# Two layers of graph attention: layer 2's TensorE code without a loop, and parts of its opening moved ahead

## The chip, the cores and the metric

The kernel runs on one core of a Trainium2 chip. Five engines work side by side, each through its own list of instructions, and they wait for each other by semaphores: TensorE (PE) multiplies matrices, VectorE (DVE) and ScalarE (ACT) work elementwise, GpSimd (POOL) does little here, and SyncE (SP) starts the transfers between main memory and the core (DMA). The metric is the device time of one execution in microseconds.

## The reference

Two layers of attention over a graph of 4096 nodes with 128 features each; `adj` is a 4096 x 4096 matrix of int32, 0 or 1.

```python
h = jnp.maximum(_layernorm(x, axis=-1), 0.0)
x = x + gnn(h, inlayer2, adj, ...)                 # layer 1, one head
h = jnp.maximum(_layernorm(x, axis=-1), 0.0)
x = x + gat(h, adj, W1, b1, W2, b2, W3, b3, a)     # layer 2, two heads of 64
# layer 2:
W1h = (h @ W1.T + b1).reshape(n, HEADS, C)         # likewise W2h, W3h
s1 = jnp.einsum('nhc,hc->nh', W1h, a1)
s2 = jnp.einsum('nhc,hc->nh', W2h, a2)
e = jax.nn.leaky_relu(s1[:, None, :] + s2[None, :, :], ALPHA)
e = jnp.where(adj[:, :, None] == 1, e, NEG)
att = jax.nn.softmax(e, axis=1)
h_prime = jnp.einsum('ijh,jhc->ihc', att, W3h)
```

## The kernel before

A logit is s1 of the destination row plus s2 of the source row through a leaky ReLU, so its exponential is a product of a factor of the row and a factor of the source, with one pair of factors where the sum is positive and another where it is negative. The kernel therefore builds two 0/1 masks, one for each sign, and lets TensorE multiply them with values that the source's factors have already scaled. f1 below is s1, the destination's part; f2 is s2, the source's. A check on the range of the logits sets a flag; where it doesn't hold, each layer has a general path of its own behind a branch (`branch`), which these inputs don't take.

**Layer 1** (one head) goes over 8 blocks of 512 destination rows and, in each, over 8 units of four 128-row source tiles. Each engine runs block 0 ahead and blocks 1 to 7 in a loop (`run_core`, `tensor_core`).

**Layer 2** (two heads) goes over 4 blocks of 1024 destination rows (`WB`; `KW` = 8 tiles), each twice, once per head: eight passes p = 0 to 7 of 8 units g. In a unit,

- SP loads the adjacency, two raw tiles of 1 MB per unit in the first pass over a block (`load_wide`), into a ring of four buffers; a load waits until VectorE has read the buffer's last content (`edge_done`). The second head uses the same edges again.
- VectorE turns each raw tile into an int8 edge tile (`vector_edge1`, line 343) in a store that takes over the space of layer 1's `f1bc0` and `featT`. In pass 0 it makes the block's own 16 edge tiles, in later passes also those of the next block, eight a pass.
- ScalarE compares f1 of the 1024 rows, which lies in every partition (`f1row`), with f2 of the source tile and writes the sign (`scalar_signs1`, line 257), four sign tiles per unit; VectorE makes some of them in later passes.
- VectorE makes the two masks: edges and signs (line 370), then edges without the first mask (line 374), in `vector_unit1`.
- TensorE multiplies (`tensor_unit1`, line 394): 8 row tiles, 4 source tiles and 2 masks are 64 matmuls; unit 0 also puts the mean of the values into each bank (line 389, from `vmean`), 8 more in a pass.

At the end of a pass ScalarE copies the low half of the sums (`scalar_low1`, line 476), VectorE adds the high half (`vector_high1`, `acc`, line 488), which frees the banks for the next pass, and finishes the rows between its next masks. It opens each pass with a copy of the row factors (`vector_factors1`, line 481). On every engine pass 0 stands ahead of a loop of three iterations over b, each with pass 2b - 1 (head 1) and pass 2b (head 0), and pass 7 behind it. On TensorE that loop's body holds 16 units.

In pass 0 VectorE has work besides: for every unit it scales four value tiles by the source's factors (`vector_product`, line 742); ScalarE rounds the product to fp16 (`scalar_split`), and VectorE makes the low part of it (`vector_low`, line 750). Products run two units ahead (`LAG`).

**Between the layers**: the last block's sums leave the banks (lines 458 and 533), VectorE adds the result to `x` and normalises it (lines 580 to 612; GpSimd takes the root). TensorE transposes the normalised rows (`transposed`, line 1427), ScalarE copies them to `featT` (line 1073), and TensorE projects them in eight blocks of 512 rows to values, f1 and f2 (`project`, line 1437). `values1` (lines 1279 to 1286) adds the constants; blocks 0 and 1 of it run while GpSimd works for the last normalisation. Then f1 is put on every partition by way of main memory: VectorE copies it (`ft`, line 1325), TensorE transposes it, ScalarE copies it (`fT`), SP writes it out (line 982) and, when that has landed, loads it twice, once per head (`row_load`, line 938). Beside that VectorE finds the ranges (`vector_range`, `vector_max`) and prepares the factors (`vector_weights`, `vector_flag`, `vector_scale`), ScalarE takes the exponentials (lines 715 to 720). Behind the branch TensorE sums all 32 value tiles with a matrix of ones (`tensor_vsum`, line 772, 64 matmuls), from which ScalarE and VectorE make `vmean` (`scalar_vsum`, `vector_mean`); TensorE's first pass waits for it.

Of the kernel before, what the change touches and what calls it, by code (L numbers as in the profile page):

```python
# [14 lines left out]
N = 4096  # L15
D = 128
# [27 lines left out]
SIGN_LEAD = (1, 2)  # L44
ROWS_AT = (4, 12)
# [3 lines left out]
def gat_program(nc, x_d, adjT_d, adj_d, x2T_d, W_d, b_d, w12_d, b12_d,  # L49
                W1_d, W2_d, W3T_d, pb1_d, pb2_d, pb3_d, a_d, out_d):  # L50
    ctx = ExitStack()
    with ctx:
# [27 lines left out]
        vmean = sb("vmean", [P, 2, 2, 65], F16)  # L80
        tiny = sb("tiny", [P, P], BF16)
# [53 lines left out]
        ft = sb("ft", [P, 2, T])  # L135
        fT = sb("fT", [2 * T, P])
# [481 lines left out]
        def run_core(eng, first, unit, before, after, at, rest=lambda: None, end={}):  # L618
# [23 lines left out]
        def vector_range(link, L):  # L642
            H = L["H"]
            link(nc.vector.tensor_scalar(nfc[:, :, 0:2 * H], fc[:, :, 0:2 * H], -1.0, None, ALU.mult))
# [131 lines left out]
        def scalar_vsum(act, L):  # L776
            CW = L["H"] * L["Wd"]
            act.wait_ge(L["vsum_mm"], 1)
            if L["i"] == 0:
                nc.scalar.activation(vsum[:, 0:CW], bank[3][:, 0:CW], ACT.Copy).then_inc(L["vsum_ready"], 1)  # L780
            else:
                nc.scalar.activation(vsum[:, 0:CW], bank[3][:, 0:CW], ACT.Copy, scale=LO / N)
                nc.scalar.activation(vmean[:, :, 0, :], bank[3][:, 0:CW].rearrange("p (h w) -> p h w", h=2), ACT.Copy,
                                     scale=1.0 / N).then_inc(vmean_high, 1)

        def vector_mean(dve):

            dve.wait_ge(vmean_high, 1)
            nc.vector.scalar_tensor_tensor(out=vmean[:, :, 1, :], in0=vmean[:, :, 0, :], scalar=-LO,
                                           in1=vsum[:, :].rearrange("p (h w) -> p h w", h=2), op0=ALU.mult,  # L790
                                           op1=ALU.add).then_inc(L1["vsum_ready"], 1)

# [12 lines left out]
        def general_sync(sp, L):  # L805
            for r in range(RAW):

                sp.wait_ge(L["adj_in"][r], 16)
# [91 lines left out]
        def _(sp):  # L900
# [39 lines left out]
            def factored0():  # L940
                loads0()
                for g in range(RAW):

                    sp.wait_ge(L0["edge_done"], NB * NG - RAW + g + 1)
                    load_wide(sp, 0, g, True)

            def general0():
                general_sync(sp, L0)
                for g in range(RAW):
                    load_wide(sp, 0, g, True)  # L950

            def factored1():
                for s in range(RAW, 2 * NG):
                    load_wide(sp, 0, s, False)
                with sp.Fori(1, NW) as b:
                    for s in range(2 * NG):
                        load_wide(sp, b, s, False)
                        if s == ROWS_AT[0]:
                            sp.wait_ge(L1["s_ready"], 2 * NG * b - NG)
# [12 lines left out]

            def general1():
                general_sync(sp, L1)
                sp.wait_ge(L1["gen_free"], 2 * T + 1)
# [27 lines left out]
        def _(act):  # L1003
# [67 lines left out]
            for c in range(NB):  # L1071
                act.wait_ge(trans_mm, c + 1)
                nc.scalar.activation(featT[:, c * IB:(c + 1) * IB], bank[c % 2][:, :], ACT.Copy).then_inc(hT_ready, 1)

            act.wait_ge(ft_mm, 1)
            nc.scalar.activation(fT[:, :], bank[0][0:2 * T, 0:P], ACT.Copy).then_inc(fT_ready, 1)
            scalar_weights(act, L1)

            def first1():

                scalar_split(act, L1, 0)
                act.wait_ge(f1_in[0], 16)
                scalar_unit1(act, 0, 0, 0, (), True)
                scalar_split(act, L1, 1)
                for g in range(1, NG):
# [3 lines left out]
                    if g == 1:  # L1089
                        scalar_vsum(act, L1)  # L1090
# [22 lines left out]
        def _(dve):  # L1113
# [8 lines left out]
            nc.vector.memset(tiny[:, :], TINY)  # L1122
            nc.vector.memset(vals[:, :, D:D + 1], 1.0)
# [39 lines left out]
            nc.vector.tensor_tensor(w3sq, rhs1[:, 0:D], rhs1[:, 0:D], ALU.mult)  # L1163
            for k in (1, 2):
# [37 lines left out]
            def core(L, first, steps, rest, end):  # L1202
# [10 lines left out]
                run_core(dve, first, unit, [lambda b: vector_factors(dve, L, b)], steps, at, rest, end)  # L1213
# [16 lines left out]
            def first1():  # L1230

                for g in range(LAG):
                    vector_split(dve, L1, g)
                    vector_edge1(dve, 0, g, True)
                for g in range(NG):
                    vector_split(dve, L1, g + LAG)

                    def edges_of_next():
                        if g < NG - 1:
# [4 lines left out]
                    if g == 1:  # L1244
                        vector_mean(dve)
# [43 lines left out]

            def values_bound():  # L1290
# [9 lines left out]

            def factored0():
                results = [lambda b, step=step: step(dve, L0, b) for step in
                           (vector_evac, vector_combine, vector_fix, vector_sum, vector_rden, vector_result)]
                core(L0, first0, results + [stats1, mean1, var1, norm1, relu1], lambda: None, {8: lambda: (values1(0), values1(1))})

            def general0():
                general_vector(dve, L0)
                with dve.Fori(0, NB) as b:
                    nc.vector.memset(pause[:, :], 0.0)
                    ln_stats(L0["ln1"], b, KT)  # L1310
                    for step in (mean1, var1, norm1, relu1):
                        step(b)
                values1(0)
                values1(1)

# [3 lines left out]
            for c in range(2, NB):  # L1319
                values1(c)  # L1320
                if c == 3:
# [3 lines left out]
            nc.vector.tensor_scalar(ft[:, :, :], fc[:, :, 0:2].rearrange("p t h -> p h t"), 1.0, None,  # L1325
                                    ALU.mult).then_inc(ft_ready, 1)
# [19 lines left out]
        def _(pe):  # L1346
# [94 lines left out]
            def factored1():  # L1441
                tensor_vsum(pe, L1, range(T)).then_inc(L1["vsum_mm"], 1)
# [10 lines left out]
            pe.wait_ge(ft_ready, 1)  # L1453
            nc.tensor.transpose(bank[0][0:2 * T, 0:P], ft[:, :, :].rearrange("p h t -> p (h t)"), ident[:, :]).then_inc(ft_mm, 1)
            tensor_max(pe, L1)
            pe.wait_ge(fT_ready, 1)
# [28 lines left out]
```

## Time and profile before

| what | value |
| --- | --- |
| median of 3 runs | 621.66 us (621.27 to 622.69) |
| the profiled execution's own time | 619.66 us |
| its span, first to last instruction | 617.9 us |
| TensorE busy | 557.6 us (90%) |
| VectorE busy | 545.7 us (88%) |
| ScalarE busy | 467.6 us (76%) |
| mean granted TensorE clock | 0.951 |

All times of the trace are microseconds from the start of the span. A row of the timeline gives start, duration, engine, line, operation and tiles (out<-in) and in brackets how long the engine had idled before it and what ended that; "issue" means nothing that the trace shows. Operations of one engine overlap a little, so that a duration is longer than the step to the next start. A row of the windows gives a stretch's busy time per engine, the granted TensorE clock as a share of full speed, the mean share of the 16 DMA engines in use and what they moved.

### The profile page before, as it was taken

Reading aid. Unit: us, or ns where it says so; the run is one execution under the profiler, and the core shown is the slowest. Engines: PE = TensorE matmul, PEld = TensorE weight load, DVE = VectorE, ACT = ScalarE, POOL = GpSimd, SP = SyncE. Lnnn points to the kernel's source line nnn. Section 1 sums busy time; section 2 is a strip of 40 time slices with the busy share of each in tenths; the row PEclk is TensorE's granted clock in tenths of the full one; section 3 lists DMA queues with packets and bytes.
Section 4 is the critical chain, followed back from the end, with each engine's and each line's share of the span. In section 5 each row is a group of like instructions: output and inputs, shape, how many; then the busy total and the mean of one; then the engine's idle time right before and its main releaser. Section 6 shows DMA issues by size and latency. Waiting matters only on the chain.

```text
span 617.9 us, 16612 instructions
## 1 busy us (share of the span) xinstructions
PE 557.6 (90%) x6535; PEld 500.9 (81%) x6535; DVE 545.7 (88%) x974; ACT 467.6 (76%) x625; POOL 22.2 (4%) x20
## 2 busy tenths in 40 slices
PE   4979999999999999997549899998899969999994
PEld 4648888888888888887538788897798968989994
DVE  3599998989899999958899999998997989879893
ACT  0579995959596776913487889898987989589860
POOL 1200001010010101010000000000000000000000
PEclk9989999999999999999667899999799986999998
DMA  8876398989898888950488877949786587852000
GB/s 271 294 256 211 107 344 286 304 279 315 280 302 280 300 281 273 329 203 3 128 315 304 311 268 242 337 165 342 258 274 239 181 319 248 294 178 82 3 19 21
DMA packets 64185, 145.92 MB, mean 236 GB/s; under 512 B 5568, under 2 KB 13440, under 8 KB 64128
## 3 DMA queue, kind: packets, MB, share of 16 engines
q1 hardware_dynamic: 59392, 142.72, 68.1%
q10 hardware_dynamic: 4736, 2.36, 1.4%
q8 instruction: 46, 0.75, 0.5%
q14 instruction: 11, 0.09, 0.0%
HBM read 142.94 MB, written 2.13 MB: 235 GB/s over the span
## 4 chain that ended last, share of the span: by engine, by line
PE 69%; DVE 18%; issue 9%; ACT 1%; DMA 1%; DVEq 0%; SPq 0%; ACTq 0%
PE banks L429 37%; PE banks L394 26%; DVE mask L370 3%; DVE mask L374 3%; PE banks L1363 2%; DVE f1bc L343 1%; DVE featT L343 1%; DVE comb_fix L497 1%; PE banks L1368 1%; DMA featT<-in_inlayer2T 1%; PE banks L389 1%; ACT sign L257 1%; PE banks L772 1%; DVE tb L742 1%; DVE xy L750 1%
## 5 line engine op out<-in xcount | busy, mean ns | idle before, releaser
L394 PE MATMUL banks<-xy,mask 128*128 128x130 f16 x4096 | 261.1, 224 | 9.1 <-DVE mask L374 6.2
L394 PEld LDWEIGHTS banks<-xy,mask 128*128 128x128 fp8e4 x4096 | 245.7, 99 | 17.1 <-issue 11.7
L257 ACT ACTIVATE sign<-edge,nfc 128x1024 int8<-128x1024 f32 x237 | 248.4, 1135 | 0.0
L429 PE MATMUL banks<-xy,mask 128*128 128x258 f16 x2048 | 232.2, 274 | 4.6 <-DVE mask L321 4.3
L429 PEld LDWEIGHTS banks<-xy,mask 128*128 128x128 fp8e4 x2048 | 200.0, 98 | 35.8 <-issue 5.2
L233 ACT ACTIVATE sign<-f1bc,nfc 128x512 int8 (+1 forms) x256 | 160.6, 719 | 0.1
L303 DVE TENSOR_SCALAR edge<-raw 128x2048 int8<-128x2048 int32 x64 | 77.9, 1220 | 0.0
L458 ACT ACTIVATE tb<-banks,uvcur 128x258 f32<-128x258 f32 x32 | 15.1, 473 | 57.5 <-PE banks L429 57.5
L313 DVE TENSOR_TENSOR mask<-edge,sign 128x512 int32<-128x512 int32 x64 | 43.5, 680 | 1.9 <-ACT sign L233 0.8
L321 DVE TENSOR_TENSOR mask<-edge,mask 128x512 int32<-128x512 int32 x64 | 43.8, 684 | 0.1
L370 DVE TENSOR_TENSOR mask<-f1bc,sign 128x1024 int32<-128x1024 int32 x32 | 38.8, 1212 | 1.8 <-ACT sign L257 1.8
L370 DVE TENSOR_TENSOR mask<-featT,sign 128x1024 int32<-128x1024 int32 x32 | 39.0, 1219 | 0.7 <-PE banks L394 0.7
L374 DVE TENSOR_TENSOR mask<-featT,mask 128x1024 int32<-128x1024 int32 x32 | 39.0, 1220 | 0.2
L374 DVE TENSOR_TENSOR mask<-f1bc,mask 128x1024 int32<-128x1024 int32 x32 | 39.1, 1220 | 0.1
L343 DVE TENSOR_SCALAR f1bc<-raw 128x2048 int8<-128x2048 int32 x32 | 38.8, 1222 | 0.1
L343 DVE TENSOR_SCALAR featT<-raw 128x2048 int8<-128x2048 int32 x32 | 38.7, 1221 | 0.0
L476 ACT ACTIVATE tb<-banks 128x520 f32<-128x520 f32 x16 | 9.7, 603 | 35.8 <-PE banks L394 35.2
L389 PE MATMUL banks<-vmean,tiny 1*128 1x130 f16 x64 | 15.6, 243 | 20.2 <-issue 9.8
L488 DVE TENSOR_TENSOR acc<-banks,tb 128x520 f32<-128x520 f32 x16 | 11.1, 698 | 23.6 <-ACT tb L476 23.6
L616 POOL TENSOR_TENSOR rstd<-vare,mhalf 128x4 f32<-128x4 f32 (+1 forms) x12 | 21.4, 1786 | 264.3 <-DVE vare L599 264.3
L389 PEld LDWEIGHTS banks<-vmean,tiny 1*128 1x128 bf16 x64 | 6.0, 93 | 29.0 <-issue 24.7
L533 DVE SCALAR_TENSOR_TENSOR acc<-banks,uvcur,tb 128x258 f32<-128x258 f32 x32 | 15.3, 484 | 14.3 <-ACT tb L458 14.2
(126 smaller groups left out, 330.5 us busy)
## 6 DMA issues: line engine op xcount, KB each, us to landing
raw<-in_adjT SPq DMA_DIRECT2D x128, 1024.0 KB, 5.6
edge<-f_rows SPq DMA_DIRECT2D x8, 512.0 KB, 6.9
x<-in_x ACTq DMA_DIRECT2D x4, 512.0 KB, 11.5
featT<-in_inlayer2T SPq DMA_DIRECT2D x4, 512.0 KB, 9.2
result<-x SPq DMA_DIRECT2D x3, 512.0 KB, 3.6
result<-x SPq DMA_DIRECT2D x2, 256.0 KB, 2.6
mask<-in_W ACTq DMA_DIRECT2D x2, 64.0 KB, 7.4
mask<-in_W SPq DMA_DIRECT2D x1, 64.0 KB, 2.7
```

The lines of the kernel that those rows point to most:

```text
L233: last = nc.scalar.activation(sign_of(L0, g, 0)[:, j * IB:(j + 1) * IB], f1bc0[:, bass.ds(b * IB, IB)], ACT.Sign, bias=nfc[:, G * g + j, 1 ...
L257: last = nc.scalar.activation(sign1(g)[:, j * WB:(j + 1) * WB], f1row[:, hh, :], ACT.Sign, bias=nfc[:, G * g + j, 2 + hh:3 + hh], scale=-1.0)
L303: nc.vector.tensor_scalar(edge[:, g % RING, :], raw[:, g % RAW, :], 0.0, ONE8, ALU.is_gt, ALU.mult).then_inc(L["edge_done"], 1)
L313: last = nc.vector.tensor_tensor(words(mask_of(L, g, 0, hh)), words(edge[:, g % RING, :]), words(sign_of(L, g, hh)), ALU.bitwise_and)
L321: last = nc.vector.tensor_tensor(words(mask_of(L, g, 1, hh)), words(edge[:, g % RING, :]), words(mask_of(L, g, 0, hh)), ALU.bitwise_xor)
L343: nc.vector.tensor_scalar(edges1(s // 2)[:, (s % 2) * 2 * WB:(s % 2 + 1) * 2 * WB], raw[:, s % RAW, :], 1.0, ONE8, ALU.is_equal, ALU.mult) ...
L370: nc.vector.tensor_tensor(words(mask1(g, 0)), words(edges1(g)), words(sign1(g)), ALU.bitwise_and).then_inc(L1["pos_done"], 1)
L374: nc.vector.tensor_tensor(words(mask1(g, 1)), words(edges1(g)), words(mask1(g, 0)), ALU.bitwise_xor).then_inc(L1["mask_ready"], 1)
L389: nc.tensor.matmul(bank[k][:, 0:130], tiny[0:1, :], vmean[0:1, hh, :, :], start=True, stop=False, skip_group_check=True)
L394: mm = nc.tensor.matmul(bank[k][:, 130 * kind:130 * kind + 130], mask1(g, kind)[:, c], v[:, G * g + j, hh, kind, :, :], start=False, stop= ...
L429: mm = nc.tensor.matmul(sums(L, k, 0)[kind], mask_of(L, g, kind, 0)[:, c], v[:, t, 0, kind, :, :], start=begin, stop=end)
L616: nc.gpsimd.tensor_tensor(rstd[:, at:at + tiles], vare[:, at:at + tiles], mhalf[:, at:at + tiles], ALU.pow).then_inc(L["rstd_done"], 1)
```

## The change

1. **TensorE's layer 2 without a loop.** `tensor_core1` writes out all eight passes.
2. **Four edge tiles ahead.** VectorE makes layer 2's first four edge tiles (`edges_ahead`) at the end of layer 1's loop, ahead of the last block's results. SP asks for raw tiles 4 to 7 right behind; they were first loaded behind layer 2's branch.
3. **f1 of the first 1024 rows goes out early.** `first_rows` copies and negates f1 and f2 of the first 8 source tiles right after the value blocks 0 and 1; TensorE transposes them behind its third projection (`c == 2`) into a free part of bank 5 and waits for ScalarE's copy ahead of the fifth; SP writes them out and loads block 0's rows. The other 24 tiles follow behind the ranges and the mean. Each write is now two transfers, one per head.
4. **First signs ahead.** ScalarE makes two of unit 0's four sign tiles ahead of the exponentials and two behind them, all in front of the branch.
5. **Mean ahead.** ScalarE's copies to `featT` also sum their rows (`accum_out`, `hsum`); the mean of the values is then one matmul with the projection's weights (`tensor_mean`) in place of 64, and it goes through VectorE, ScalarE and VectorE again. The places of the ones in `vmean` are set at the start.
6. **Products 0 and 1** stand ahead of VectorE's branch.

```diff
-            for g in range(NG):
-                tensor_unit1(pe, 0, 0, g, True)
-            with pe.Fori(1, NW) as b:
-                for g in range(NG):
-                    tensor_unit1(pe, 2 * b - 1, 1, g, False)
-                for g in range(NG):
-                    tensor_unit1(pe, 2 * b, 0, g, False)
-            for g in range(NG):
-                tensor_unit1(pe, 2 * NW - 1, 1, g, False)
+            for p in range(2 * NW):
+                for g in range(NG):
+                    tensor_unit1(pe, p, p % 2, g, p == 0)
...
# run_core: behind the loop, ahead of the last block's steps
+            tail()
...
+            def edges_ahead():
+                for s in range(RAW):
+                    vector_edge1(dve, 0, s, True)
...
-                core(L0, first0, ..., {8: lambda: (values1(0), values1(1))})
+                core(L0, first0, ..., {8: lambda: (values1(0), values1(1), first_rows())}, edges_ahead)
...
# SP, layer 1's end
                     load_wide(sp, 0, g, True)
+                for s in range(RAW, 2 * RAW):
+                    load_wide(sp, 0, s, False)
...
-            sp.wait_ge(fT_ready, 1)
-            sp.dma_start(f1_rows, fT[:, :]).then_inc(f1_out, 16)
-            sp.wait_ge(f1_out, 16)
+            rows_out(0, slice(0, KW))
+            sp.wait_ge(f1_out, 32)
             for hh in range(2):
                 row_load(sp, 0, hh)
+            rows_out(1, slice(KW, T))
...
# ScalarE
-                nc.scalar.activation(featT[...], bank[c % 2][:, :], ACT.Copy).then_inc(hT_ready, 1)
+                nc.scalar.activation(featT[...], bank[c % 2][:, :], ACT.Copy,
+                                     accum_out=hsum[:, c:c + 1]).then_inc(hT_ready, 1)
+                if c == ROWS_BANK - 1:
+                    act.wait_ge(ft_mm, 1)
+                    nc.scalar.activation(fT[0:2 * KW, :], ...).then_inc(fT_ready, 1)
-            act.wait_ge(ft_mm, 1)
-            nc.scalar.activation(fT[:, :], bank[0][0:2 * T, 0:P], ACT.Copy).then_inc(fT_ready, 1)
+            act.wait_ge(f1_in[0], 16)
+            scalar_signs1(act, 0, 0, 0, True, (), 0, 2)
             scalar_weights(act, L1)
+            scalar_signs1(act, 0, 0, 0, True, (), 2, G)
+            act.wait_ge(ft_mm, 2)
+            nc.scalar.activation(fT[:, :], bank[0][0:2 * (T - KW), 0:P], ACT.Copy).then_inc(fT_ready, 1)
...
# VectorE
+            def first_rows():
+                dve.wait_ge(v_ready, 2)
+                nc.vector.tensor_scalar(nfc[:, 0:KW, :], fc[:, 0:KW, :], -1.0, None, ALU.mult)
+                vector_rows(0, slice(0, KW))
...
-            nc.vector.tensor_scalar(ft[:, :, :], ...).then_inc(ft_ready, 1)
             vector_range(link, L1)
+            vector_hsum(link)
             vector_weights(link, L1)
             vector_flag(link, L1)
+            vector_rows(1, slice(KW, T))
             vector_scale(L1)
+            for g in range(LAG):
+                vector_product(dve, L1, g)
...
# VectorE, first1
-                for g in range(LAG):
-                    vector_split(dve, L1, g)
-                    vector_edge1(dve, 0, g, True)
+                vector_mean(dve)
                 for g in range(NG):
                     vector_split(dve, L1, g + LAG)
+                    if g == 0:
+                        vector_mean_low(dve)
                     def edges_of_next():
-                        if g < NG - 1:
+                        if 0 < g < NG - 1:
...
# TensorE
             for c in range(NB):
+                if c == ROWS_BANK - 1:
+                    pe.wait_ge(fT_ready, 1)
                 project(c)
                 if c + 2 < NB:
                     transposed(c + 2)
+                if c == 2:
+                    pe.wait_ge(ft_ready, 1)
+                    nc.tensor.transpose(bank[ROWS_BANK][...], ft[0]..., ident[:, :]).then_inc(ft_mm, 1)
             tensor_max(pe, L1)
+            tensor_mean(pe)
+            pe.wait_ge(ft_ready, 2)
+            nc.tensor.transpose(bank[0][0:2 * (T - KW), 0:P], ft[1]..., ident[:, :]).then_inc(ft_mm, 1)
...
-                tensor_vsum(pe, L1, range(T)).then_inc(L1["vsum_mm"], 1)
                 pe.wait_ge(L1["vsum_ready"], 1)
                 tensor_core1(pe)
```

## Rows read from the trace of the kernel before

**Rows 1.** Windows: stretch, length, busy per engine, clock, DMA share, GB/s.
```profile
core 0: us, PE busy (x) PEld busy (x) DVE busy (x) ACT busy (x) POOL busy (x), PEclk, DMA share, GB/s
273.00:278.00 5.00, 5.00 (x47) 4.35 (x45) 0.16 (x1) 0.48 (x1) 0.00 (x0) 1.00 0.00 0
...
430.10:434.67 4.57, 0.00 (x1) 0.03 (x1) 3.60 (x4) 4.57 (x5) 0.00 (x0) 0.91 0.90 324
578.35:610.10 31.75, 31.68 (x522) 30.21 (x520) 24.29 (x34) 19.95 (x21) 0.00 (x0) 1.00 0.05 11
```
**Rows 2.** Timeline of TensorE: first matmul of passes 2, 3, 5 and 7.
```profile
396.98 0.21 PE L389 MATMUL banks<-vmean,tiny 1*128 1x130 f16 x1 [1.10 <-DVE acc L488]
...
434.67 0.26 PE L389 MATMUL banks<-vmean,tiny 1*128 1x130 f16 x1 [4.60 <-issue]
...
508.04 0.27 PE L389 MATMUL banks<-vmean,tiny 1*128 1x130 f16 x1 [5.17 <-issue]
...
578.35 0.23 PE L389 MATMUL banks<-vmean,tiny 1*128 1x130 f16 x1
```
**Rows 3.** Chain that ended last: start, duration, what, how many.
```profile
79.52 200.33 PE banks L429 x1792
...
317.46 2.27 DVE f1bc L343 x2
```
**Rows 4.** Timeline of VectorE: factor copies of passes 1 to 4, 7; one `acc`.
```profile
357.62 0.16 DVE L481 TENSOR_SCALAR uvcur<-uv 128x8 f32 x1
...
391.53 0.16 DVE L481 TENSOR_SCALAR uvcur<-uv 128x8 f32 x1
...
424.70 0.17 DVE L481 TENSOR_SCALAR uvcur<-uv 128x8 f32 x1
...
459.80 0.17 DVE L481 TENSOR_SCALAR uvcur<-uv 128x8 f32 x1
...
543.20 0.70 DVE L488 TENSOR_TENSOR acc<-banks,tb 128x520 f32<-128x520 f32 x1 [5.02 <-ACT tb L476]
...
573.05 0.17 DVE L481 TENSOR_SCALAR uvcur<-uv 128x8 f32<-128x8 f32 x1
```
**Rows 5.** Timeline between the layers.
```profile
272.10 0.17 DVE L523 TENSOR_SCALAR uvcur<-uv 128x8 f32<-128x8 f32 x1
277.26 0.48 ACT L458 ACTIVATE tb<-banks,uvcur 128x258 f32<-128x258 f32 x1 [12.86 <-PE banks L429]
...
287.72 1.11 DVE L605 TENSOR_SCALAR vals<-x,bag,rstd 128x128 f32<-128x128 f32 x4
...
293.58 1.14 PE L1437 MATMUL banks<-rhs,featT 128*128 128x132 f32 x8 [0.85 <-DVE fc L1286]
```
**Rows 6.** Timeline of VectorE: first product, unit 0's second mask, mean.
```profile
302.51 1.24 DVE L742 TENSOR_TENSOR tb<-vals,E 128x1040 f32<-128x1040 f32 x1 [0.87 <-DVE E L707]
...
312.80 1.22 DVE L374 TENSOR_TENSOR mask<-f1bc,mask 128x1024 int32<-128x1024 int32 x1
...
320.78 0.29 DVE L789 SCALAR_TENSOR_TENSOR vmean<-vmean,vsum 128x130 f16<-128x130 f16 x1
```
**Rows 7.** Timeline of TensorE: pass 0's first matmul, unit 5, units 6 and 7.
```profile
321.22 0.26 PE L389 MATMUL banks<-vmean,tiny 1*128 1x130 f16 x1 [8.88 <-DVE vmean L789]
...
348.56 5.42 PE L394 MATMUL banks<-xy,mask 128*128 128x130 f16 x64 [2.64 <-issue]
354.25 7.53 PE L394 MATMUL banks<-xy,mask 128*128 128x130 f16 x128 [0.28 <-issue]
```
**Rows 8.** Timeline: f1's write, ScalarE's first exponential and unit 0's signs.
```profile
296.84 0.53 SPq L982 DMA_DIRECT2D f_rows<-fT  x1
...
299.31 0.35 ACT L715 ACTIVATE E<-fc,ng 128x32 f32<-128x32 f32 x1 [2.50 <-DVE ng L693]
...
304.85 4.25 ACT L257 ACTIVATE sign<-edge,nfc 128x1024 int8<-128x1024 f32 x4
```
**Rows 9.** Windows of one microsecond, columns as in rows 1.
```profile
304.00:305.00 1.00, 1.00 (x6) 1.00 (x6) 1.00 (x2) 1.00 (x2) 0.00 (x0) 0.50 0.03 12
...
349.00:350.00 1.00, 1.00 (x12) 1.00 (x10) 1.00 (x2) 1.00 (x2) 0.00 (x0) 0.50 0.95 360
```

More of the change, by code:

```diff
@@ L44 @@
 SIGN_LEAD = (1, 2)
+ROWS_BANK = 5
 ROWS_AT = (4, 12)
@@ L80, in gat_program @@
         vmean = sb("vmean", [P, 2, 2, 65], F16)
+        hsum = sb("hsum", [P, NB + 1])
+        b3lo = sb("b3lo", [P, D])
         tiny = sb("tiny", [P, P], BF16)
@@ L616, in pool_rstd, with run_core @@
             nc.gpsimd.tensor_tensor(rstd[:, at:at + tiles], vare[:, at:at + tiles], mhalf[:, at:at + tiles], ALU.pow).then_inc(L["rstd_done"], 1)
-        def run_core(eng, first, unit, before, after, at, rest=lambda: None, end={}):
+        def run_core(eng, first, unit, before, after, at, rest=lambda: None, end={}, tail=lambda: None):
             first()
@@ L643, in vector_range @@
             H = L["H"]
-            link(nc.vector.tensor_scalar(nfc[:, :, 0:2 * H], fc[:, :, 0:2 * H], -1.0, None, ALU.mult))
+            rest = slice(KW if L is L1 else 0, T)
+            link(nc.vector.tensor_scalar(nfc[:, rest, 0:2 * H], fc[:, rest, 0:2 * H], -1.0, None, ALU.mult))
             nc.vector.tensor_reduce(st[:, 0:2 * H], fc[:, :, 0:2 * H].rearrange("p t c -> p c t"), AX.X, ALU.max)
@@ L774, in tensor_vsum, with vector_hsum, tensor_mean, heads_of @@
             return mm
[L776 to L784, printed above, removed]
-        def vector_mean(dve):
[L788 to L791, printed above, removed]
+        def vector_hsum(link):
+            link(nc.vector.tensor_reduce(hsum[:, NB:NB + 1], hsum[:, 0:NB], AX.X, ALU.add))
+            nc.vector.tensor_scalar(pvb[:, :], ones[:, :], hsum[:, NB:NB + 1], None, ALU.mult).then_inc(L1["vsum_mm"], 1)
+        def tensor_mean(pe):
+            pe.wait_ge(L1["vsum_mm"], 1)
+            nc.tensor.matmul(bank[3][:, 0:D], pvb[:, :], rhs1[:, 0:D], start=True, stop=True).then_inc(L1["vsum_mm"], 1)
+        def heads_of(row):
+            return row.rearrange("p (h w) -> p h w", h=2)
+        def vector_mean(dve):
+            dve.wait_ge(L1["vsum_mm"], 2)
+            nc.vector.scalar_tensor_tensor(out=vsum[:, 0:D], in0=bank[3][:, 0:D], scalar=LO / N, in1=b3lo[:, :],
+                                           op0=ALU.mult, op1=ALU.add).then_inc(vmean_high, 1)
+        def scalar_mean(act):
+            act.wait_ge(vmean_high, 1)
+            nc.scalar.activation(vmean[:, :, 0, 0:D // 2], heads_of(vsum[:, 0:D]), ACT.Copy, scale=1.0 / LO).then_inc(vmean_high, 1)
+        def vector_mean_low(dve):
+            dve.wait_ge(vmean_high, 2)
+            nc.vector.scalar_tensor_tensor(out=vmean[:, :, 1, 0:D // 2], in0=vmean[:, :, 0, 0:D // 2], scalar=-LO,
+                                           in1=heads_of(vsum[:, 0:D]), op0=ALU.mult, op1=ALU.add).then_inc(L1["vsum_ready"], 1)
         def branch(eng, L, factored, general):
@@ L950, in general0 @@
                     load_wide(sp, 0, g, True)
+                for s in range(RAW, 2 * RAW):
+                    load_wide(sp, 0, s, False)
             def factored1():
-                for s in range(RAW, 2 * NG):
+                for s in range(2 * RAW, 2 * NG):
                     load_wide(sp, 0, s, False)
@@ L979, in _, with rows_out @@
             branch(sp, L0, factored0, general0)
-            sp.wait_ge(fT_ready, 1)
-            sp.dma_start(f1_rows, fT[:, :]).then_inc(f1_out, 16)
-            sp.wait_ge(f1_out, 16)
+            def rows_out(part, tiles):
+                sp.wait_ge(fT_ready, part + 1)
+                for hh in range(2):
+                    n = tiles.stop - tiles.start
+                    sp.dma_start(f1_rows[hh * T + tiles.start:hh * T + tiles.stop, :],
+                                 fT[hh * n:hh * n + n, :]).then_inc(f1_out, 16)
+            rows_out(0, slice(0, KW))
+            sp.wait_ge(f1_out, 32)
             for hh in range(2):
                 row_load(sp, 0, hh)
+            rows_out(1, slice(KW, T))
             branch(sp, L1, factored1, general1)
@@ L1122, in _ @@
             nc.vector.memset(tiny[:, :], TINY)
+            nc.vector.memset(vmean[:, :, 0, D // 2:D // 2 + 1], 1.0)
+            nc.vector.memset(vmean[:, :, 1, D // 2:D // 2 + 1], 0.0)
             nc.vector.memset(vals[:, :, D:D + 1], 1.0)
@@ L1200, in relu1, with core @@
                 ln_relu(dve, L0["ln1"], b, b + 1)
-            def core(L, first, steps, rest, end):
+            def core(L, first, steps, rest, end, tail):
                 at = STEPS_AT[L["i"]]
@@ L1211, in unit @@
                     vector_unit(dve, L, b, g, first, within)
-                run_core(dve, first, unit, [lambda b: vector_factors(dve, L, b)], steps, at, rest, end)
+                run_core(dve, first, unit, [lambda b: vector_factors(dve, L, b)], steps, at, rest, end, tail)
             def first0():
@@ L1288, in values1, with vector_rows @@
                 last.then_inc(v_ready, 1)
+            def vector_rows(part, tiles):
+                nc.vector.tensor_scalar(ft[part][:, :, :], fc[:, tiles, 0:2].rearrange("p t h -> p h t"), 1.0, None,
+                                        ALU.mult).then_inc(ft_ready, 1)
+            def first_rows():
+                dve.wait_ge(v_ready, 2)
+                nc.vector.tensor_scalar(nfc[:, 0:KW, :], fc[:, 0:KW, :], -1.0, None, ALU.mult)
+                vector_rows(0, slice(0, KW))
             def values_bound():
@@ L1303, in factored0 @@
                            (vector_evac, vector_combine, vector_fix, vector_sum, vector_rden, vector_result)]
-                core(L0, first0, results + [stats1, mean1, var1, norm1, relu1], lambda: None, {8: lambda: (values1(0), values1(1))})
+                core(L0, first0, results + [stats1, mean1, var1, norm1, relu1], lambda: None, {8: lambda: (values1(0), values1(1), first_rows())}, edges_ahead)
             def general0():
@@ L1312, in general0 @@
                         step(b)
+                edges_ahead()
                 values1(0)
                 values1(1)
+                first_rows()
             branch(dve, L0, factored0, general0)
```

30 lines of the change are left out of this document (15 added, 15 removed).

## The prediction

> **What bounds the kernel now.** I read first the windows per stretch, then TensorE's timeline at the starts of passes, the chain of waits, and VectorE's timeline. Layer 2 is eight passes (1024 destination rows, one head each) of 520 matmuls. Pass 0 starts layer 2; passes 1 to 6 are the loop, two to an iteration; pass 7 stands behind it. In pass 7 VectorE has no edge tiles, and TensorE is busy 31.68 of 31.75 us [rows 1]: that is its pace.
>
> TensorE enters pass 2, in the middle of the loop's body, 1.10 us late and waiting for VectorE's `acc`, and pass 7, behind the loop, without any wait. Passes 3 and 5 begin an iteration by a jump back: there it idles 4.60 and 5.17 us with "issue" as the cause, nothing that the trace shows [rows 2]. In the 4.57 us before pass 3 ScalarE is busy throughout and VectorE 3.60 us, and TensorE's granted clock falls inside the pause (mean 0.91) [rows 1]. Layer 1's loop jumps back too, with a body of 256 matmuls where this one has 1040, and its 1792 matmuls are one piece of the chain [rows 3]. So it is the long body's jump that stalls, not every jump.
>
> What a stall costs in the end is VectorE's to show. Its factor copy (line 481) opens each pass: 357.62 for pass 1, then 391.53, 424.70, 459.80 for passes 2 to 4, and 573.05 for pass 7 [rows 4]. Passes without a stall in their reach take it 33.91 (pass 1), 33.17 (pass 2, even) and 35.10 us (pass 3, odd; the stall at its start is not felt on VectorE until its end). TensorE, slower than usual after a stall, ends the pass late: the `acc` that closes pass 5 waits 5.02 us [rows 4]. From pass 1 to pass 7 VectorE needs 573.05 - 357.62 = 215.43 us.
>
> Between the layers VectorE stands still from 272.27 until ScalarE copies the last sums at 277.26 [rows 5], and from 273 to 278 the DMA moves nothing [rows 1]. Pass 0 is VectorE's: from the first product at 302.51 [rows 6] its products, edge tiles, low parts and masks follow each other to 357.62. TensorE sums the 64 value tiles meanwhile, waits 8.88 us for `vmean` and begins at 321.22; by unit 5 it has caught up and waits 2.64 us again [rows 7].
>
> **The loop taken out.** The jumps behind passes 2 and 4 go. Each later pass then follows as pass 2 follows pass 1, and VectorE's periods repeat: 33.91 + 33.17 + 35.10 + 33.17 + 35.10 + 33.17 = 203.62 us from pass 1 to pass 7, against 215.43: **11.81 us less**. Next late is VectorE itself, with the usual wait of an odd pass, which the 35.10 holds. The two pauses alone measure 9.77 us, the low clock behind them is the rest; I bound this term by 9.8 and 12.5. TensorE's start of pass 7, 5.30 us behind the factor copy (578.35 against 573.05), its 31.75 us and the tail of 7.80 us (610.10 to 617.9) stay. The four passes of added code are straight, like the way from pass 1 to pass 2, which has no unexplained pause.
>
> **Edge tiles ahead.** Four edge tiles move on VectorE to the end of layer 1's loop, at 1.135 us each (two in a row advance the chain by 2.27 [rows 3]): 272.1 + 4.5 = 276.6, the factor copy of 0.17 us [rows 5] with it 276.8, before ScalarE's 277.26. Their raw tiles are there by 273, as the DMA is empty then. So they cost nothing, under a cover of 0.4 us; without the cover up to 4.5 us would come back. Pass 0 loses 4.54 us. SP's next four loads move to 273.5 to 277, into the empty queue: 4.2 MB at the 324 GB/s of the pause [rows 1] is 13 us, to near 288.
>
> **Rows ahead.** VectorE's first copy of f1 (`first_rows`, two small operations) stands ahead of the last normalisation at 287.72 [rows 5]: at most 0.17 us each by the factor copy, +0.3 us on the path, since VectorE works without a break there. TensorE waits for it behind its third projection and so does its fourth some 1.3 us later, but its last projection waits for VectorE's `fc` anyway, 0.85 us [rows 5]; nothing. ScalarE's `accum_out` has no row; it lies between 0 and one more operation per copy (0.48 us for 258 columns [rows 5], so up to 1 us), off the path for the same reason; I take nothing, and 0.5 for the range. The write leaves SP near 289 (287.7 + 0.3, a transpose and a small copy) behind the raw loads. Before, it took from the write's issue at 296.84 [rows 8] until the DMA was idle again by 304 [rows 9], 7.2 us, for the rows to be on every partition: so near 296 now, and ScalarE's first two signs (four take 4.25 us) are done by 298.3, ahead of the exponentials that start at 299.31 behind `ng` [rows 8]. That cover is 1 us; a later landing is paid one for one.
>
> **Mean and products ahead.** The 64 summing matmuls go; `hsum` with one matmul takes their place. TensorE can start unit 0 when its mask is there (end of the second mask at 314.02 before [rows 6]), near 310.5 instead of 321.22. That gains nothing by itself, since VectorE paces the pass. On VectorE: two `hsum` operations, 0.1 us net beside its wait for the row maxima (bounds 0 and 0.4); second copy of rows +0.15; two mean operations for one of 0.29 [rows 6], +0.3; the old f1 copy -0.15; no edge tile between the two masks of unit 0, so that the second waits for the first, +0.1. Products 0 and 1 move ahead of the branch: the 0.87 us that VectorE idles before the first product [rows 6] then lies behind them and stays, or is covered by them (0 to -0.9); I take 0, as no row shows a branch covered.
>
> **Sum of pass 0:** -4.54 + 0.3 + 0.1 + 0.15 + 0.3 - 0.15 + 0.1 = **-3.7 us** (bounds -2.5 and -5.0). It arrives at the end of pass 0 if TensorE's last two units run as now, 7.53 us for 128 matmuls [rows 7].
>
> **Total:** -11.8 - 3.7 = -15.5 us. The profiled execution spans 617.9 and takes 619.66 us, 1.76 more; the change gives it a span of 602.4 and 604.2 us. The median shown, 621.66, is 2.0 above that execution; the same 15.5 us off gives **606.2**. The bounds give 621.66 - 12.3 = 609.4 and 621.66 - 17.5 = 604.2.
>
> **Rivals.** *The clock in pass 0.* Starting early, TensorE waits in each unit: six VectorE operations of about 1.14 us make 6.8 us, and 64 matmuls need 3.8. After the one such gap of before, 2.64 us, the granted clock was 0.50 (1.2 GHz) [rows 9] and the 64 matmuls took 5.42 us, yet that fits in 6.8, and the 128 behind them ran at full pace again [rows 7]. Should those last 128 run at 0.50 too, they take about twice 7.53 us: 606.2 + 7.5 = **613.7**. I give it 0.08, because a slow unit fills its own gap. The Trainium skill (TensorE: Matmul & The Clock Gate, Loop structure matters more than you think) speaks for this rival: long waits between bursts of matmuls send TensorE cold, and the change puts such waits into pass 0.
>
> *The first pass gains nothing:* late rows, late edge tiles or ScalarE eat the 3.7 us. For it: covers of only 0.4 and 1 us. Against: the empty DMA. Then the loop alone counts, 621.66 - 11.8 = **609.9**; 0.15.
>
> *The stall isn't removed:* the pause comes with the amount of code and not with the jump, and two long pauses stay. Then only pass 0 counts, 621.66 - 3.7 = **618.0**. Against it: passes 2 and 7 begin in straight code without such a pause; 0.05.
>
> *Slower:* TensorE's straight code does not arrive in time, and each of the six boundaries between passes 1 and 7 pauses as the two jumps do now. A pause costs 11.81 / 2 = 5.9 us, so 606.2 + 6 x 5.9 = **641.6**. It decides from three pauses on (17.7 against 15.5 gained). For it: the code doubles. Against it: the boundaries 1 to 2 and 6 to 7 are straight already and show 1.10 us, explained, and none; 0.05.
>
> **How the numbers follow.** Forecast 0.67, first pass without gain 0.15, clock 0.08, stall not removed 0.05, slower 0.05. The range takes in the bounds and the second case with a little for the spread of the runs (621.27 to 622.69): 603.8 to 610.6, which leaves out 0.18. About 0.2% is what a measurement of this kernel can tell from no change; four cases are faster by more. A row load late by some 15 us would cancel the gain or pass it, so 0.03 is taken from these (0.02 to no change, 0.01 to slower): faster 0.92, same 0.02, slower 0.06.
>
> **What would show it.** Right: no "issue" wait of several us ahead of passes 3 and 5, and a granted clock of 1.00 across both; VectorE's factor copy of pass 1 near 353.9 and of pass 7 near 557.5; four edge tiles between 272 and 277 with ScalarE's copy at 277.3 unmoved; TensorE's first matmul of layer 2 near 310.5. Wrong: exponentials held up behind ScalarE's signs (late rows), a factor copy of pass 1 later than 356, pauses at pass boundaries, or a granted clock of 0.50 in pass 0's last two units.

## The result and the profile after

The changed kernel takes **602.95 us** (median of four executions, 602.18 to 603.34) where the kernel before took 621.46 beside it (618.9 to 622.69): ratio 0.9706, 95% interval 0.9674 to 0.9738. The forecast was 606.2 us in a range of 603.8 to 610.6; the time lies 0.85 us below the range. The profiled execution took 602.91 us with a span of 601.1, 16.8 us less than the profiled one of before; the medians lie 18.5 us apart.

VectorE's timeline of the changed kernel, which answers to [rows 4] and [rows 5]; the factor copy is now line 478, the copy ahead of the last block's sums line 520:

```profile
271.49 4.64 DVE L346 TENSOR_SCALAR f1bc<-raw 128x2048 int8<-128x2048 int32 x4
276.03 0.18 DVE L520 TENSOR_SCALAR uvcur<-uv 128x8 f32<-128x8 f32 x1
276.67 0.48 ACT L455 ACTIVATE tb<-banks,uvcur 128x258 f32<-128x258 f32 x1 [12.85 <-PE banks L426]
...
352.34 0.17 DVE L478 TENSOR_SCALAR uvcur<-uv 128x8 f32 x1
...
386.24 0.17 DVE L478 TENSOR_SCALAR uvcur<-uv 128x8 f32 x1
...
419.42 0.17 DVE L478 TENSOR_SCALAR uvcur<-uv 128x8 f32 x1
...
454.52 0.17 DVE L478 TENSOR_SCALAR uvcur<-uv 128x8 f32 x1
...
555.98 0.16 DVE L478 TENSOR_SCALAR uvcur<-uv 128x8 f32<-128x8 f32 x1
```

The four edge tiles fill the gap between the layers; they and the factor copy behind them end 0.5 us ahead of ScalarE's copy, which still waits for TensorE as in [rows 5]. Passes 1, 2 and 3 take 33.90, 33.18 and 35.10 us as before, and from pass 1 to pass 7 it is now 203.64 us.

TensorE's windows for passes 3, 5 and 7 (columns as in [rows 1]), and its timeline in pass 0 (as [rows 7]) and at pass 4:

```profile
424.80:459.98 35.18, 32.24 (x520) 30.20 (x521) 34.19 (x42) 33.45 (x34) 0.00 (x0) 1.00 0.80 277
...
493.10:528.26 35.16, 32.22 (x520) 30.20 (x520) 34.19 (x42) 33.45 (x34) 0.00 (x0) 1.00 0.80 276
...
561.40:593.30 31.90, 31.56 (x520) 30.12 (x519) 24.29 (x34) 20.20 (x21) 0.00 (x0) 1.00 0.05 10
```

```profile
309.20 0.27 PE L392 MATMUL banks<-vmean,tiny 1*128 1x130 f16 x1 [7.53 <-DVE mask L377]
...
329.59 3.85 PE L397 MATMUL banks<-xy,mask 128*128 128x130 f16 x64 [3.00 <-issue]
336.44 3.85 PE L397 MATMUL banks<-xy,mask 128*128 128x130 f16 x64 [3.00 <-issue]
343.28 3.85 PE L397 MATMUL banks<-xy,mask 128*128 128x130 f16 x64 [3.00 <-issue]
348.97 7.53 PE L397 MATMUL banks<-xy,mask 128*128 128x130 f16 x128 [1.84 <-issue]
...
459.98 0.21 PE L392 MATMUL banks<-vmean,tiny 1*128 1x130 f16 x1 [1.10 <-DVE acc L485]
```

No pass starts behind an unexplained pause any more, the granted clock is 1.00 through passes 3 and 5, and VectorE is the busiest there, 34.19 of 35.18 us, with ScalarE (33.45) close behind. In pass 0 TensorE starts when unit 0's second mask (L377) is there, and from unit 2 on it waits 2 to 3 us ahead of each unit but the last; VectorE sets the pace of this pass.

### The profile page after: what moved, and what is told of

Same layout as the page of the kernel before. It is cut to its first block, busy times and chain, and to the rows that moved or that the text cites. A ratio compares the mean times of both kernels' runs of the same rounds, so it can differ in the third digit from the quotient of the medians.

```text
span 601.1 us, 16448 instructions
## 1 busy us (share of the span) xinstructions
PE 539.6 (90%) x6474; PEld 483.6 (80%) x6474; DVE 546.4 (91%) x982; ACT 468.5 (78%) x633; POOL 22.2 (4%) x20
## 4 chain that ended last, share of the span: by engine, by line
PE 56%; DVE 22%; issue 14%; ACT 6%; DMA 1%; DVEq 1%; SPq 0%; ACTq 0%
PE banks L426 33%; PE banks L397 18%; DVE mask L377 5%; DVE mask L373 5%; ACT sign L236 3%; PE banks L1411 2%; DVE comb_fix L494 2%; DVE featT L346 1%; PE banks L1416 1%; ACT sign L260 1%; ACT vals L1036 1%; ACT xy L763 1%; DMA featT<-in_inlayer2T 1%; DVE f1bc L346 1%; DVE x L513 1%
## 5 line engine op out<-in xcount | busy, mean ns | idle before, releaser
L397 PE MATMUL banks<-xy,mask 128*128 128x130 f16 x4096 | 252.9, 220 | 20.9 <-issue 13.0
L397 PEld LDWEIGHTS banks<-xy,mask 128*128 128x128 fp8e4 x4096 | 237.5, 97 | 29.4 <-issue 24.8
L426 PEld LDWEIGHTS banks<-xy,mask 128*128 128x128 fp8e4 x2048 | 200.1, 98 | 36.0 <-issue 5.1
L455 ACT ACTIVATE tb<-banks,uvcur 128x258 f32<-128x258 f32 x32 | 15.1, 472 | 57.8 <-PE banks L426 57.8
L377 DVE TENSOR_TENSOR mask<-featT,mask 128x1024 int32<-128x1024 int32 x32 | 39.1, 1223 | 0.2
L377 DVE TENSOR_TENSOR mask<-f1bc,mask 128x1024 int32<-128x1024 int32 x32 | 39.1, 1223 | 0.1
L392 PE MATMUL banks<-vmean,tiny 1*128 1x130 f16 x64 | 14.6, 228 | 11.2 <-DVE mask L377 7.5
## 6 DMA issues: line engine op xcount, KB each, us to landing
x<-in_x ACTq DMA_DIRECT2D x4, 512.0 KB, 12.8
```

The lines of the kernel that those rows point to most:

```text
L377: nc.vector.tensor_tensor(words(mask1(g, 1)), words(edges1(g)), words(mask1(g, 0)), ALU.bitwise_xor).then_inc(L1["mask_ready"], 1)
L392: nc.tensor.matmul(bank[k][:, 0:130], tiny[0:1, :], vmean[0:1, hh, :, :], start=True, stop=False, skip_group_check=True)
L397: mm = nc.tensor.matmul(bank[k][:, 130 * kind:130 * kind + 130], mask1(g, kind)[:, c], v[:, G * g + j, hh, kind, :, :], start=False, stop= ...
L426: mm = nc.tensor.matmul(sums(L, k, 0)[kind], mask_of(L, g, kind, 0)[:, c], v[:, t, 0, kind, :, :], start=begin, stop=end)
```

## The experiments

In all of them the way of VectorE is measured from ScalarE's first copy between the layers (L455, or its line in that kernel) to the factor copy of pass 1, and from there to that of pass 7. For the kernel before these are 80.36 and 215.43 us, for the changed one 75.67 and 203.64.

**The loop alone.** The kernel before with this edit and nothing else:

```diff
-            with pe.Fori(1, NW) as b:
-                ...
+            for p in range(2 * NW):
+                for g in range(NG):
+                    tensor_unit1(pe, p, p % 2, g, p == 0)
```

> The kernel before with one part of the change alone: TensorE's layer 2 written out as eight passes without a loop. If the two pauses come from the jumps back, no pause of several us stands ahead of passes 3 and 5, VectorE's way from the factor copy of pass 1 to that of pass 7 falls from 215.4 to 203.6 us, and the time is near 609.7 us (621.5 less 11.8), or near 608 if the loop also makes the 2 us by which the median of the kernel before stands above its profiled execution. If the amount of code makes the pauses, they stay and the time is near 621.5.

Measured: 606.45 us (605.55 to 607.16), beside 620.56 (617.65 to 623.72) of the kernel before; ratio 0.977, interval 0.9725 to 0.9816. The ways are 80.17 and 203.65 us: the first as before, the second as after. No TensorE start of a pass in the loop has a pause. The pauses are the loop's, and the amount of code is not their cause. The time is below both expected values, 609.7 and 608, which were taken from the high base of 621.5. In the profiles the span falls by 12.8 us, from 617.9 to 605.1: 11.8 are the loop, and 0.8 is an earlier start that the edit doesn't touch. The kernel is also steadier: 1.6 us from the fastest to the slowest of four executions, against 6.1 in nine of the kernel before on the same chip.

**All but the loop.** The changed kernel with the loop of [rows 2] put back:

> The changed kernel with TensorE's loop of three iterations put back, all else changed. If the jumps make the pauses, 4 to 5 us of idle time before passes 3 and 5 return, the way from pass 1 to pass 7 is 214 to 218 us again, and the time is 615 to 617 us. If the earlier start of layer 2 gives TensorE enough lead to hide a pause, the time is near 603 to 608 us.

Measured: 615.45 us (613.37 to 616.83). The ways are 75.72 and 216.80 us.

```profile
429.47 0.21 PE L392 MATMUL banks<-vmean,tiny 1*128 1x130 f16 x1 [4.44 <-issue]
...
504.48 0.26 PE L392 MATMUL banks<-vmean,tiny 1*128 1x130 f16 x1 [5.00 <-issue]
```

Both pauses are back and nearly as long as before, so that the early start hides nothing, and the way to pass 1 stays as short as in the changed kernel: the two parts are independent.

**One jump.** The changed kernel with a loop of two iterations:

```diff
-            for p in range(2 * NW):
+            for g in range(NG):
+                tensor_unit1(pe, 0, 0, g, True)
+            with pe.Fori(1, NW - 1) as b:
+                ...
+            for p in range(2 * NW - 3, 2 * NW):
```

> The changed kernel with a loop of two iterations over passes 1 to 4 on TensorE, passes 5 to 7 straight: one jump back, behind pass 2. If each jump costs on its own, one pause of 4 to 5 us stands before pass 3, none before pass 5, and the time is near 609 us (603.0 and half of 11.8). If the loop costs as a whole (its set-up, its waits against registers), the time is near 615 or near 603.

Measured: 608.10 us, four executions from 605.62 to 610.07. One pause, before pass 3; pass 5 starts without one. So the jump counts, not the loop as a whole. The spread was not expected, and the same kernel was profiled again:

> The kernel with one jump once more, for a second profile. Its first runs lay between 605.6 and 610.1 us. If what differs is the cost of the jump, the way from pass 1 to pass 7 (207.3 us in the first profile, at 605.6 us) differs by as much as the time; if not, it is 207.3 us again at whatever time.

It took 609.86 us and 210.21 us from pass 1 to pass 7, against 605.62 and 207.29: 2.92 of the 4.24 us lie in the loop's passes, 1.26 in the start of the kernel (ScalarE's first copy at 276.94 against 275.68). So not all of the difference is the jump's. TensorE's timeline at the start of pass 3, in the first profile and then in the second:

```profile
428.57 0.21 PE L392 MATMUL banks<-vmean,tiny 1*128 1x130 f16 x1 [4.72 <-issue]
```

```profile
429.51 0.26 PE L392 MATMUL banks<-vmean,tiny 1*128 1x130 f16 x1 [4.45 <-issue]
```

One window ten microseconds behind it in each, in the same order (columns as in [rows 1]):

```profile
439.00:440.00 1.00, 1.00 (x21) 1.00 (x19) 1.00 (x3) 1.00 (x3) 0.00 (x0) 1.00 0.88 360
```

```profile
439.00:440.00 1.00, 1.00 (x13) 1.00 (x11) 1.00 (x2) 1.00 (x2) 0.00 (x0) 0.50 0.90 221
```

The pause is nearly as long in both. What differs is the granted clock behind it: back at 1.00 after 3.6 us of matmuls in the first, still at 0.50 after ten in the second. VectorE paid 3.66 us for the jump in the first (490.42 - 453.58 = 36.84 for pass 4, against 33.18) and 6.40 in the second (39.58).

**The kernel before, again.** Twice, without an edit:

> The kernel before once more, for a second profile of it: its time is expected between 619 and 622.7 us. If what differs between its executions comes from the loop, the way from pass 1 to pass 7 differs from 215.4 us by as much as the span differs from 617.9; if it comes from elsewhere, that way is 215.4 us again and the difference lies ahead of pass 1.

> The kernel before for a third profile. If the two jumps make what differs between its executions, the way from pass 1 to pass 7 (215.4 and 216.2 us in the first two) differs from these by as much as the span, less the 0 to 0.9 us by which the start of layer 2 wanders.

They took 619.50 and 618.86 us; from pass 1 to pass 7 216.15 and 212.83. The third has the shortest loop of the three, and a start 1.8 us later than the first (ScalarE's copy at 279.09 against 277.26), twice what was expected of it: TensorE's first long stretch of matmuls waits 4.16 us for a load there, 2.43 in the first. So two things spread the kernel before: the jumps with the clock behind them (12.50 and 9.18 us above 203.65, after 11.78 in the first profile), and the wander of its first loads. No execution above 620 us was profiled; that the slowest ones are slow by their jumps is likely, not shown.

**Products behind the branch.** The changed kernel with products 0 and 1 in `first1` again, next to the changed kernel itself on the same chip:

```diff
             vector_scale(L1)
-            for g in range(LAG):
-                vector_product(dve, L1, g)
...
+                for g in range(LAG):
+                    vector_product(dve, L1, g)
                 vector_mean(dve)
```

> The changed kernel once more, as the base for the three runs on the same chip: 602 to 603.5 us, the way from pass 1 to pass 7 in 203.6 us.

> The changed kernel with products 0 and 1 back behind VectorE's branch. If the products cover the branch, VectorE idles some 0.8 us again before its first product, and the factor copy of pass 1 and the time are 0.8 us later (603.8 us). If the branch costs nothing in either place, or something else starts the products, 603.0 us.

Measured: 603.99 us (602.76 to 604.22) beside 603.07 (602.94 to 603.72). VectorE's first product, and below it in the changed kernel:

```profile
302.55 1.24 DVE L741 TENSOR_TENSOR tb<-vals,E 128x1040 f32<-128x1040 f32 x1 [0.87 <-DVE E L706]
```

```profile
301.13 0.22 DVE L706 TENSOR_SCALAR E<-E 128x128 f32<-128x128 f32 x1
301.27 0.12 PEld L1509 LDWEIGHTS banks<-ident,ft_b 128*48 128x48 f32 x1 [2.58 <-DVE ft_b L1321]
301.27 0.41 PE L1509 MATMUL banks<-ident,ft_b 128*48 128x128 f32 x1 [2.29 <-DVE ft_b L1321]
301.46 1.24 DVE L741 TENSOR_TENSOR tb<-vals,E 128x1040 f32<-128x1040 f32 x1
```

The 0.87 us of [rows 6] return in front of the products and are gone where the products stand first, and they show up nowhere behind them: the branch is covered. The way to pass 1 is 76.45 us, 0.77 longer, which rests on the two profiles; the times of the executions overlap.

**Edge tiles back.** The changed kernel with the first four edge tiles in pass 0, and their next loads behind the branch:

```diff
-                for s in range(RAW, 2 * RAW):
-                    load_wide(sp, 0, s, False)
...
+                for g in range(LAG):
+                    vector_edge1(dve, 0, g, True)
...
-                        if 0 < g < NG - 1:
+                        if g < NG - 1:
...
-                core(L0, first0, ..., edges_ahead)
+                core(L0, first0, ...)
```

> The changed kernel with the first four edge tiles back in pass 0, and raw tiles 4 to 7 loaded behind the branch again. If VectorE's work sets pass 0, the way from its first product to the factor copy of pass 1 is 4.5 us longer and the time is near 607.5 us. If something else sets pass 0 now (ScalarE's signs, TensorE), it is near 603 to 605 us.

Measured: 607.02 us (606.47 to 607.26); the way to pass 1 is 80.17 us, 4.49 longer than in the run beside it (75.68). VectorE's work sets pass 0, and the tiles were free in the gap. This kernel still has all other parts of the new opening, and its way is only 0.19 us shorter than the 80.36 of before. Less the 0.77 of the products, the early rows, signs and mean cost an estimated 0.6 us by themselves, where the prediction's sum has 0.8 for them; whether the edge tiles would gain as much without them was not run.

**A longer body in layer 1.** The changed kernel with fewer and longer jumps in layer 1:

```diff
-            with pe.Fori(1, NB) as b:
-                for g in range(NG):
-                    tensor_unit(pe, L, b, g, False)
+            for g in range(NG):
+                tensor_unit(pe, L, 1, g, False)
+            with pe.Fori(0, 2) as c:
+                for i in range(3):
+                    for g in range(NG):
+                        tensor_unit(pe, L, 3 * c + (2 + i), g, False)
```

> The changed kernel with layer 1's TensorE loop made longer: blocks 0 and 1 straight, then two iterations of three blocks, a body of 768 matmuls in place of 256, with one jump back instead of six. TensorE sets the time there, so that a pause is paid in full. If only a body longer than TensorE holds stalls, and 768 matmuls (1536 instructions) still fit, nothing changes: 603.0 us and no gap in layer 1. If every jump over more than layer 1's 256 matmuls stalls, one gap of 3 to 5 us stands behind block 4, the granted clock falls after it, and the time is 606 to 609 us.

Measured: 605.24 us (603.21 to 605.72), 2.2 us more than the changed kernel on that chip, and neither expectation was right on where:

```profile
79.04 200.32 PE L426 MATMUL banks<-xy,mask 128*128 128x258 f16 x1792 [0.31 <-DVE acc L533]
...
281.98 0.60 PE L1478 MATMUL banks<-ident,vals 128*128 128x128 f32 x4
286.88 1.92 PE L1488 MATMUL banks<-rhs,featT 128*128 128x132 f32 x8 [4.30 <-issue]
```

Layer 1 shows no gap: a jump over 768 matmuls costs nothing. But a pause of 4.30 us stands ahead of the second block's projection, in code that was not edited, some dozen matmuls behind the jump that leaves layer 1's branch. The way to pass 1 is 78.28 us, 2.60 longer. That the edit's other code length moved this stretch to where its code had not been brought yet is a guess; it wasn't tried.

**A wait filled.** When passes 1, 3 and 5 of the changed kernel open, VectorE waits 0.49, 1.15 and 1.14 us for ScalarE between the halves of the sums. One edge tile was moved there:

```diff
+                if half == 1:
+                    between()                  # vector_edge1(dve, b + 1, 1, False)
...
-                        if edges and hh == 1 and g > 0:
+                        if edges and hh == 1 and g > 1:
```

> The changed kernel with one step moved: in passes 1, 3 and 5 VectorE makes the next block's second edge tile between the two halves of the high sums, where it waits 1.1 us for ScalarE, instead of between the masks of unit 1. If that wait is VectorE's only loss there, passes 3 and 5 take 34.0 instead of 35.1 us each and the time is 600.5 to 601.5 us. If ScalarE's signs or the banks that come free for TensorE set these passes instead, 603 us.

> The changed kernel beside it on the same chip: 602.5 to 603.7 us.

Measured: 602.33 us (602.02 to 603.19) beside 603.04 (602.95 to 603.32). The passes are no shorter, 35.11 us for passes 3 and 5; in the profiles the difference lies in the start (ScalarE's copy at 276.16 against 276.84). VectorE's waits over layer 2 in this kernel, and below in the changed one (total, times, longest):

```profile
DVE acc L487 <- ACT tb L473: 10.5, 6, 6.2
DVE mask L373 <- ACT sign L260: 2.9, 8, 0.5
```

```profile
DVE acc L485 <- ACT tb L473: 13.3, 9, 6.2
DVE mask L373 <- ACT sign L260: 1.5, 6, 0.3
```

The three waits for the sums went, 2.8 us, and the waits for signs grew from 1.5 to 2.9 us. So VectorE's wait there is not what holds passes 3 and 5 at 35.1 us; whether ScalarE does stays open. With overlapping runs this is no proven gain over the changed kernel.

## Why the prediction was wrong, step by step

| step | forecast | profiles | where |
| --- | --- | --- | --- |
| first copy of rows, sums, old copy, up to the flag | +0.25 | +0.18 | 301.35 - 277.26 = 24.09, then 300.94 - 276.67 = 24.27 |
| from the flag to the first product | +0.15 | -0.64 | 302.51 - 301.35 = 1.16, then 301.46 - 300.94 = 0.52 |
| from the first product to pass 1 | -4.14 | -4.23 | 357.62 - 302.51 = 55.11, then 352.34 - 301.46 = 50.88 |
| from pass 1 to pass 7 | -11.81 | -11.79 | 215.43, then 203.64 |
| from pass 7 to the end | 0 | +0.27 | 617.9 - 573.05 = 44.85, then 601.1 - 555.98 = 45.12 |
| sum | -15.5 | -16.2 | and 0.59 earlier at ScalarE's first copy: -16.8 |

**The step that failed is the base:** "the same 15.5 us off gives 606.2" subtracts the change from 621.66, the median of three runs, 2.0 us above the profiled execution from which all terms were read. The changed kernel's runs don't carry these 2.0 us. Over 29 executions of the kernel before, two of them profiled again, the median is 619.97 us (616.59 to 623.72), and over 12 of the changed kernel 603.02 (602.18 to 603.72). These differ by 16.95 us, close to the 16.8 of the profiles. So the three runs were in part a high draw, and in part the change takes away what makes the base uncertain: with jumps the executions spread over 7.1 us, without them over 1.5. From the profiled execution the prediction itself has 604.2 us.

**The branch ahead of the products** was a mis-sized term: "I take 0, as no row shows a branch covered", with 0 to -0.9 as its bounds. It is covered, worth 0.77 us by the run with the products behind it. The 0.59 us ahead of the first copy are luck between two executions: the first load came sooner, and TensorE's first long stretch began at 7.61 instead of 8.57. In the run with the loop alone, which leaves this part as it was, it began at 7.62.

**The loop** was right in mechanism and size: VectorE's periods repeat as forecast, and the loop alone gives 203.65 us. The price of the jumps is no constant, though: the third profile of the kernel before has 9.18 us, below the prediction's bound of 9.8.

**The edge tiles** were right: 4.49 us by the run with them put back, and their cover was 0.5 us, as forecast. **The rows** came sooner than forecast: the write left at 288.17 and ScalarE began its first signs at 293.46 after 0.82 us of waiting, 5.4 us before the exponentials at 298.90.

**The clock in pass 0** did not fall in the profile after. The rival assumed a fall in the waits; the granted clock is 1.00 from 314 to the end of pass 0, with three gaps of 3.00 us in it, where a single gap of 2.64 us had halved it before [rows 7, 9]. Windows of the changed kernel, columns as in [rows 1], one behind a gap and one inside the next:

```profile
329.00:330.00 1.00, 0.41 (x8) 0.44 (x9) 1.00 (x2) 0.07 (x1) 0.00 (x0) 1.00 0.84 287
335.00:336.00 1.00, 0.00 (x0) 0.00 (x0) 1.00 (x2) 0.91 (x1) 0.00 (x0) 1.00 0.75 152
```

But that is one execution. In the profile of the same kernel beside the last experiment the clock did fall behind two of the gaps:

```profile
329.83 5.45 PE L397 MATMUL banks<-xy,mask 128*128 128x130 f16 x64 [2.64 <-issue]
336.68 3.84 PE L397 MATMUL banks<-xy,mask 128*128 128x130 f16 x64 [1.40 <-issue]
343.52 5.45 PE L397 MATMUL banks<-xy,mask 128*128 128x130 f16 x64 [3.00 <-issue]
349.22 7.53 PE L397 MATMUL banks<-xy,mask 128*128 128x130 f16 x128 [0.25 <-issue]
```

```profile
345.00:346.00 1.00, 1.00 (x12) 1.00 (x10) 1.00 (x2) 1.00 (x2) 0.00 (x0) 0.50 1.00 397
```

The same is seen with the loop put back, in the first profile with one jump, with the products behind and with the edge tiles back, so in five of ten profiles with most of the new opening. It cost nothing: the way to pass 1 is 75.74 us in this profile and 75.67 in the other, because a unit at 0.50 takes 5.45 us where VectorE needs 6.85, and the last 128 matmuls ran at 1.00. So the rival was right that the clock can fall, and the prediction right that a slow unit fills its own gap. The Trainium skill (TensorE: Matmul & The Clock Gate, Loop structure matters more than you think), named for that rival, has TensorE go cold in long waits between bursts. The traces agree in part: gaps of 3.00 us here were followed by 0.50 in one execution and by 1.00 in another, while the pauses at the jumps, 4.4 to 5.2 us, were each followed by 0.50.

**Slower by code** did not happen: eight passes of straight code show no unexplained pause. The jumps that cost nothing are over bodies of 256 and 768 matmuls, the one that costs is over 1040. The Trainium skill (Runtime: NRT & Kernel Launch, Instruction fetch mechanics) says that TensorE holds 2048 instructions, that fetch runs ahead in sequence, and that a taken branch to code no longer held has to wait for it. With a weight load and a matmul each, the three bodies are an estimated 512, 1536 and 2080 instructions, and the traces agree with it. No body between 768 and 1040 matmuls was run, and the loops of the two layers differ in more than their length, so that the jump is shown as the cause of the pauses, and the loading of code only argued.

## What to carry to other kernels

A pause at the head of a loop body that no semaphore explains, and that the straight code in the middle of the same body doesn't show, is the price of the jump; it is paid again in the granted clock behind it, and both go when a long body is written out, while short bodies can stay loops. Price a change from one profiled execution to another and keep the spread of the runs apart, above all where the change removes what makes the runs spread. An engine with gaps of several microseconds between two stages can take work of the next stage there, if its inputs are on hand; check who reads its results first. Don't conclude from one profile that a gap leaves the clock alone: look at a second execution, and ask whether the slow stretch has room.

## What the runs showed of the hardware

A jump's price varies by a factor of nearly two, 3.66 and 6.40 us in two executions of one kernel, and with it the granted clock, which is back at 1.00 only 3.6 or 11.2 us behind the first matmul, after pauses of nearly the same length (4.72 and 4.45 us). Behind a gap of 3.00 us between matmuls it was halved in one execution of a kernel and not in another. The flag and the branch leave VectorE idle for 0.87 us, and for nothing that shows when 2.4 us of work are issued ahead of them. An edit in one stage can put a pause of 4.30 us into unedited code of the next. ScalarE's summed copies (`accum_out`) add an operation of 0.19 us each, which held up nothing: TensorE's first projection starts 4.19 us behind ScalarE's first copy, and 4.20 before:

```profile
283.84 0.60 ACT L1096 ACTIVATE featT<-banks 128x512 f32<-128x512 f32 x1 [0.65 <-PE banks L1475]
284.33 0.19 ACT L1096 ACTIVATION_READ_ACCUMULATOR featT<-banks 128x1 f32 x1
```
